# Reordering ScalarE, VectorE and TensorE work inside the slots of a linear-attention stage

### What does this kernel compute?

```python
x = x + 0.5 * _L0_ffn_ref(_layernorm(x), ...)
x = x + _L0_attn_ref(_layernorm(x), ...)
x = x + 0.5 * _L0_ffn_ref(_layernorm(x), ...)
x = x + 0.5 * _L1_ffn_ref(_layernorm(x), W1, b1, W2, b2)
x = x + _L1_attn_ref(_layernorm(x), w_q, w_k, w_v, w_o, gate, memories, memory_norms)
x = x + 0.5 * _L1_ffn_ref(_layernorm(x), W1, b1, W2, b2)

# _L1_attn_ref, 16 heads of 16
sq, sk = elu(q) + 1, elu(k) + 1
out_m = einsum('bhsd,mhde->mbhse', sq, memories) / clip(einsum('bhsd,mhd->mbhs', sq, memory_norms), EPS)[..., None]
weights = softmax(rel.mean(axis=-1), axis=0)          # rel: the same denominators, before the clip
mem_out = einsum('mbhse,mbh->bhse', out_m, weights)
local = cumulative(sq, sk, v) / clip(den, EPS)[..., None]
out = (g * mem_out + (1 - g) * local) @ w_o.T

# _L1_ffn_ref
h = gelu(x @ ternary(W1).T + b1)                      # 1024 wide
out = h @ ternary(W2).T + b2
```

### What was edited?

On TensorE the three transposes of NU come ahead of the two of Y. On ScalarE the copy to NU comes ahead of the copy to YTH; the four key copies (`keys`, at j = 3) move from behind the copy to VK1 to the end of the slot, behind the copies to L; and of two FFN units in a slot the second comes behind YTH (on VectorE behind YTL and `low`).

```diff
@@ attn1_pe
                     bank = attn1_take(pe, "l", n)
+                if 0 <= p < NT:
+                    pe.wait_ge(n_nu, p + 1)
+                    for c in range(3):
+                        t = pe.transpose(bank[:, 128 * c:128 * c + 128], NU[p % 2][:, 128 * c:128 * c + 128],
+                                         ident[:, :])
+                    t.then_inc(n_lx, 1)
                 if 0 <= y < NT:
                     pe.wait_ge(n_p, 3 * y + 3)
                     for k in range(2):
                         t = pe.transpose(bank[:, 512 + 128 * k:640 + 128 * k], Y[y % 2][:, 128 * k:128 * k + 128],
                                          ident[:, :])
                     t.then_inc(n_yx, 1)
-                if 0 <= p < NT:
-                    pe.wait_ge(n_nu, p + 1)
-                    for c in range(3):
-                        t = pe.transpose(bank[:, 128 * c:128 * c + 128], NU[p % 2][:, 128 * c:128 * c + 128],
-                                         ident[:, :])
-                    t.then_inc(n_lx, 1)
@@ attn1_act
                     act.activation(VK1[n % 2][:, 0:512], pair1("v", n)[:, 0:512], ACT.Copy).then_inc(n_vke, 1)
                     if j == 2:
                         norm(act, *chunk(64 + i + 1))
-                    if j == 3 and i < NS:
-                        keys(i)
                 if n == 66:
                     act.wait_ge(n_lx, NT)
-                for u in beside.get(n, ()):
+                for u in beside.get(n, ())[:1]:
                     ffn1_unit_act(act, 5, u)
+                if 0 <= m < NT:
+                    act.wait_ge(n_it, m + 1)
+                    if m > 1:
+                        act.wait_ge(n_lx, m - 1)
+                    act.activation(NU[m % 2][:, :], PS[6][:, 0:384], ACT.Copy).then_inc(n_nu, 1)
                 if 0 <= y < NT:
                     act.wait_ge(n_yx, y + 1)
                     if y:
                         act.wait_ge(n_op, y)
                     act.activation(YTH[:, :], half1(1, "l", n)[:, 0:256], ACT.Copy).then_inc(s_yh, 1)
-                if 0 <= m < NT:
-                    act.wait_ge(n_it, m + 1)
-                    if m > 1:
-                        act.wait_ge(n_lx, m - 1)
-                    act.activation(NU[m % 2][:, :], PS[6][:, 0:384], ACT.Copy).then_inc(n_nu, 1)
+                for u in beside.get(n, ())[1:]:
+                    ffn1_unit_act(act, 5, u)
                 if 0 <= p < NT:
                     act.wait_ge(n_lx, p + 1)
@@
                     if j in (1, 2):
                         proj(i, j - 1)
+                    if j == 3:
+                        keys(i)
@@ attn1_dve
-                for u in beside.get(n, ()):
+                for u in beside.get(n, ())[:1]:
                     ffn1_unit_dve(dve, 5, u)
@@
                 if n <= NT and j == 0:
                     low(i)
+                for u in beside.get(n, ())[1:]:
+                    ffn1_unit_dve(dve, 5, u)
                 if 0 <= p < NT:
```

### Where does the old version spend its time?

The page is one execution under the profiler, slowest core; times in us unless marked ns, Lnnn a source line. Parts: engine busy times, 40 slices in busy tenths (PEclk is TensorE's granted clock), DMA queues, the critical chain, the costliest instruction groups (busy, mean ns, idle before and its releaser), DMA issues. The chain is left out here.

```text
span 2519.0 us, 77962 instructions
## 1 busy us (share of the span) xinstructions
PE 2403.4 (95%) x32130; PEld 2106.3 (84%) x32130; DVE 1894.6 (75%) x4447; ACT 1403.5 (56%) x2427; POOL 1290.4 (51%) x1392
## 2 busy tenths in 40 slices
PE   4999999999999989999999999999999999989999
PEld 3888888888888868888888899978888888868998
DVE  8999899768778879999996666656666666675664
ACT  4555555443434335555565788854454454447886
POOL 5878888721111128889996433213434444464331
PEclk9999999999999989999999999999999999999999
DMA  5000000001011110000000000000000000000111
GB/s 192 1 7 1 1 1 1 1 20 26 24 25 24 24 50 1 1 1 1 1 1 1 19 1 1 1 15 20 18 18 18 19 17 17 20 5 26 34 35 42
DMA packets 67727, 46.10 MB, mean 18 GB/s; under 512 B 13216, under 2 KB 66352, under 8 KB 67376
## 3 DMA queue, kind: packets, MB, share of 16 engines
q1 hardware_dynamic: 67376, 41.13, 5.8%
HBM read 15.91 MB, written 8.40 MB: 10 GB/s over the span
## 5 line engine op out<-in xcount | busy, mean ns | idle before, releaser
L1625 DVE TENSOR_TENSOR gHl<-gHf,gHh 128x512 fp32r<-128x512 f32 x256 | 187.2, 733 | 181.3 <-ACT gHh L1603 181.2
L247 POOL TENSOR_SCALAR ve<-mv 128x4 f32<-128x4 f32 x96 | 22.1, 231 | 558.6 <-DVE mv L237 554.3
L46 PE MATMUL ps<-WGH,XTH 128*128 128x512 f32 (+1 forms) x768 | 300.8, 392 | 6.1 <-ACT fSG L697 4.5
L48 PE MATMUL ps<-WGL,XTH 128*128 128x512 f32 (+1 forms) x768 | 291.5, 380 | 0.0
L47 PE MATMUL ps<-WGH,XTL 128*128 128x512 f32 (+1 forms) x768 | 290.7, 378 | 0.0
L697 ACT ACTIVATE fSG<-ps 128x704 f32<-128x704 f32 x128 | 97.1, 758 | 314.1 <-PE ps L48 314.1
L843 POOL TENSOR_TENSOR fHTL<-fHTF,fHTH 128x768 fp32r<-128x768 f32 x128 | 235.9, 1843 | 63.1 <-ACT fHTF L706 63.1
L1576 PE MATMUL ps<-W2T,gHh 128*128 128x256 f32 x1024 | 256.5, 283 | 0.0
L1578 PE MATMUL ps<-W2T,gHl 128*128 128x256 f32 x1024 | 253.9, 281 | 0.0
L46 PE MATMUL ps<-WDH,fHTH 128*128 128x256 f32 x768 | 221.9, 289 | 2.8 <-issue 2.8
L1599 ACT ACTIVATE gHf<-ps,B 128x512 f32<-128x512 f32 x256 | 175.9, 687 | 76.2 <-PE ps L1560 72.2
(11 more groups left out here) (257 smaller groups left out, 7071.7 us busy)
## 6 DMA issues: line engine op xcount, KB each, us to landing
X<-in_x SPq DMA_DIRECT2D x16, 512.0 KB, 8.8
a0vp<-a0vt SPq DMA_DIRECT2D x256, 32.0 KB, 2.2
a1vp<-a1vk SPq DMA_DIRECT2D x256, 32.0 KB, 2.2
out<-X SPq DMA_DIRECT2D x16, 512.0 KB, 2.9
tws<-in_w SPq DMA_DIRECT2D x2, 1024.0 KB, 7.7
WN<-in_wgu SPq DMA_DIRECT2D x3, 384.0 KB, 7.0
a0km<-in_wqkv SPq DMA_DIRECT2D x2, 384.0 KB, 3.2
a1pry<-in_aw SPq DMA_DIRECT2D x1, 768.0 KB, 4.6
```

The costliest lines, as they stand in the source:

```text
L46: e.matmul(o, hh, mh, start=first, stop=False)
L48: return e.matmul(o, hh, ml, start=False, stop=last)
L1625: dve.tensor_tensor(Hl[S][m % 8][:, :], Hf[S][m % 4][:, :], Hh[S][m % 8][:, :].bitcast(F32), ALU.subtract).then_inc(s_hl, 1)
```

### How long did it take before?

| | |
|---|---|
| time, median of 3 (us) | 2522.41 |
| lowest, highest (us) | 2520.9, 3116.89 |
| profiled execution: its time, its span (us) | 2520.9, 2519.0 |
| busy over the span: TensorE, VectorE, ScalarE, GpSimd | 95%, 75%, 56%, 51% |
| attention slots | about 1665 to 2276 us |
| the last FFN | about 2276 to 2519 us |

### What did the forecast say?

TensorE was taken as the bound, busy 510.47 of 525 us between 1700 and 2225 us, so added idle time shows in the end. Terms of 16 + 1 + 2 = 19 us gave 2541 us, range 2524 to 2551.

### Faster or slower?

The edit cost 0.95% of the run time.

| | before | after |
|---|---|---|
| time, median (us) | 2520.9 (11 runs) | 2547.22 (11 runs) |
| lowest, highest (us) | 2516.47, 3116.89 | 2534.45, 2555.77 |
| span of the profiled execution (us) | 2519.0 | 2548.3 |

The ratio is 1.0095, 95% interval 1.0073 to 1.0118: 24 us slower (0.0095 x 2521), 18 to 30. The one run of 3116.89 us is left out of the ratio. The times of after scatter over 21 us; those of before, without it, over 14 us (2516.47 to 2530.59).

A forecast was written before the change was run, and what follows sets the result against it.

The forecast's parts named there:

- The path: Attention slots: moved key copies run behind the L copy, delaying the copy to VK1 and the recall that needs its bank pair.
- Its size: Slots n = 12 to 60: VK1 copy ends near 2003.7 instead of 2002.12, recall 1.25 us later, 13 times: 16 us.
- The slots before 12: Slots 4 and 8, ahead of the 13 slots that pay for the recall: about 1 us added.
- The swapped transposes: Attention slots: the swap brings YTH 0.36 us later, which the wait for VK1 hides.
- The end slots: FFN units 3, 5, 7 wait for GELUs behind YTH: about 3 us, less 1 us from earlier YTL; net 2 us.
- The other side: Recall has unseen slack behind VK1, and YTH passing a GELU and its copy in four end slots gains whole: 2517 us.
- The sum: Whole kernel: 16 us steady slots, 1 us slots 4 and 8, 2 us end; 19 us slower, 2541 us.

### Why was the prediction right, and which steps missed?

Forecast were 2541 us, 2524 to 2551, and no change beyond 2%; measured were 2547.22 us and a ratio of 1.0095 (1.0073 to 1.0118). A slot is the work of 128 tokens, a chunk four slots; the copy to VK1 is ScalarE's copy of a slot's keys and values out of their PSUM pair (two banks), and the recall is the group of matmuls of TensorE that reads the memories.

**The main cause** is the move of the four key copies on ScalarE from behind the copy to VK1 to the end of the slot. Moved alone they made the kernel 1.0077 times as slow (1.0048 to 1.0106), 19 of the 24 us; with them alone put back into the changed kernel, it was at 1.0036, 15 us better. They stand ahead of the next slot's copy to VK1 there, that copy ends late, and TensorE waits for its PSUM pair: 13 new waits of the recall, once a chunk, 0.65 us each (1.0 us where the keys alone are moved).

**The path, forecast: the keys (2.55 us) would run into the next slot's copy to VK1, and the recall, whose bank pair that copy empties, would wait for it.** Right. After, TensorE's recall waited for the copy to VK1 13 times, 8.3 us in total, and before never. ScalarE takes its instructions in order: the copy's input was ready, and it started only when the keys were nearly through (it at 2019.36, they until 2019.47). This is what the Trainium skill, "PSUM — Partial Sum Buffer", Engine vs sequencer instructions, states, that the queues of ScalarE, VectorE and GpSimd are strict FIFO; this trace agrees. The rest of the mechanism was tested without the keys: with them left in place and the copy to VK1 made 0.44 us longer, the recall came 0.22 us later.

**Its size, forecast: the copy to VK1 would end 1.6 us later and the recall begin 1.25 us later in each of 13 slots, 16 us.** Slightly too large. With the keys moved alone the copy ended 1.31 us later and the recall began 1.09 us later, counted from the key transposes of the same slot; with the whole change a chunk is 1.02 us longer, 13.3 us in all. The forecast put the durations of ScalarE's copies end to end behind the copy to L, but they overlap: after, the keys start at 2016.90 and the copy to L ends at 2017.03, the copy to VK1 starts at 2019.36 and the keys end at 2019.47, 0.24 us together. The slack behind the copy was in the forecast, at about 0.3 us instead of 0.22. The rest of the 15.8 us between slots 12 and 63 lies in single slots, 1.3 us of it in slots 61 and 62.

**The slots before 12, forecast: about 1 us.** This term was too small: slots 4 to 9 lost 5.9 us in the profile. There is no recall there, but the copy to VK1 has another reader, the DMA that fills VP1 for the next slot's numerators, and some of those slots are short (slots 3, 4, 7 and 8 took 6 us before). From the waits of TensorE after, 1673 to 1740 us:

```profile
PE ps L1832 <- DMA a1vp<-a1vk: 1.4, 2, 0.9
PE ps L1881 <- issue: 1.0, 1, 1.0
PE ps L1857 <- ACT a1km L1994: 0.8, 2, 0.6
```

The numerators (L1832) wait for the DMA, 1.4 us in two slots, and the scores for the late keys, 0.8 us; neither wait was there before. In slot 9 the granted clock, as a share of full speed, fell besides. The windows of after show it (stretch, length, busy us of TensorE, its weight loads, VectorE, ScalarE and GpSimd, then granted clock and DMA):

```profile
1724.40:1728.00 3.60, 2.74 (x94) 2.05 (x94) 2.05 (x6) 0.83 (x2) 0.78 (x2) 1.00 0.19 45
1728.00:1731.00 3.00, 2.00 (x82) 1.67 (x79) 1.38 (x3) 0.09 (x1) 0.00 (x0) 1.00 0.07 17
1731.00:1734.00 3.00, 3.00 (x10) 2.41 (x9) 0.85 (x2) 0.92 (x3) 0.78 (x2) 0.50 0.00 0
```

TensorE was busy for 4.74 of the 6.60 us ahead, and then ran at 0.50 for 3 us; that slot alone took 12.66 us instead of 9.00. That this lower clock came of the late keys isn't shown: in four executions with at least two of the key copies in their old place (the FFN units split alone, two keys moved, VK1 in eight pieces, the keys put back) the stretch at 0.50 came in slot 10 instead, which then took 12.4 us instead of 10.85. With the keys put back into the changed kernel, slots 4 to 10 so lost 2.3 us; with them moved, 5.9. About 3.6 us of difference is what these two single executions put on the keys, where about 1 was forecast. In the steady stretch after, from 1740 to 2220 us, the clock stayed at 1.00; in the one profiled execution with the keys moved alone, two of the 13 slots with the new wait paid 1.5 us for the clock besides 1.1 for the wait.

**The swapped transposes (those of NU ahead of those of Y), forecast: YTH 0.36 us later, hidden by the wait for VK1.** Right in the steady slots: alone they cost 0.32 us a chunk, on top of the keys nothing (1.02 us against 1.09). But they aren't free by themselves: alone they made the kernel take 1.0038 times as long, 10 us, of which the trace explains 4 to 6.

**The end slots (FFN units beside the attention), forecast: 3 us of waits for GELUs behind YTH less 1 us from the earlier YTL, 2 us net.** The waits are as forecast, the cost is larger: 5.1 us for the GELUs instead of 2.0, and with the split alone 4.3 us for YTL instead of 5.2. Timed alone the split cost 1.0024 (1.0011 to 1.0038), 6 us, more than these waits show, and with the whole change 4.1 us are lost behind slot 63. What makes the difference stays open.

**The other side, forecast: the recall has more slack than was seen, and passing a GELU is gained whole, 2517 us.** Neither came. The slack is 0.22 us, far from the 1.3 us that it would take, and the split FFN units alone made the kernel slower by 1.0024.

**The sum, forecast: 16 + 1 + 2 = 19 us.** It came out near the 24 measured partly by luck. In the profile the steady term was too large by 2.7 us (13.3), the one of the first slots too small by 4.9 (5.9) and the one of the end too small by 2.1 (4.1).

Left open: in the profile after, 3.2 us were lost ahead of slot 4, where the granted clock was 0.54 (1664 to 1670 us) against 1.00 before. With the keys moved alone it was 4.3 us at that point and with the swap alone 5.2, but with the keys back and the swap kept the start was 3.6 us earlier than before. It follows no part of the change and is taken as the scatter of single executions. The parts timed alone add up to 35 us (19 + 10 + 6), the whole is 24; overlap in the steady slots accounts for 5 of these 11 us (1.09 + 0.32 - 1.02 = 0.39 us, 13 times), and the intervals are wide enough for the rest.

### What carries over to other kernels?

Before work is moved within an in-order engine, ask what then stands directly behind it, and who waits for that: here a copy with 0.22 us of slack came behind 2.6 us of work that had had 2.16 us of idle time to spare where it was. A buffer out of a ring has two kinds of waiters, those that read it and those that take its place later; find both, with their slack, in every kind of slot (the full ones, and the short ones at the start). And when durations of one engine are put end to end to see when something ends, look whether its instructions overlap. Half of the work moved may cost nothing where the whole costs 19 us: with two of the four key copies moved the kernel took 1.0006 times as long (0.9991 to 1.0022).

### What did the runs show of the hardware that had not been expected?

- Short idle gaps in a stage that is otherwise near full can be followed by the lower clock, and need not be: with the keys moved alone, 13 slots had 1.0 us of new idle time, and in two of them a granted clock of 0.50 followed and cost 1.5 us more; the other eleven took 9.1 to 9.3 us. The same gaps can go either way: slot 10 idled 0.58 and 0.98 us in the profile before and stayed at 1.00, and with the FFN units split alone it idled 0.57 and 0.98 us, was at 0.50 after that, and took 1.6 us longer.
- Idle times of TensorE of about a microsecond that the profile puts down to nothing came once or twice in the steady stretch of several runs (1.2 us with the keys moved alone, 1.0 us with the swap alone, 1.1 and 0.9 us with VK1 in eight pieces), and not in the profile before. What they are stays open; they aren't bound to one part of the change.
- Eight copies of 64 columns by ScalarE from PSUM took 1.04 us from the first start to the last end, though a single one has a duration of at least 0.217 us, 1.74 us for eight: consecutive copies overlap, and durations don't add up to occupancy.
